# Attention with TensorE in double steps, and its last unit moved into the output projection

**Profiler page.** The page is one execution under the profiler, slowest core; times in us unless marked ns, Lnnn a source line. Parts: engine busy times, 40 slices in busy tenths (PEclk is TensorE's granted clock), DMA queues, the critical chain, the costliest instruction groups (busy, mean ns, idle before and its releaser), DMA issues. The chain is left out here.

```text
span 1194.9 us, 21362 instructions
## 1 busy us (share of the span) xinstructions
PE 1082.0 (91%) x7552; PEld 767.5 (64%) x7552; DVE 876.7 (73%) x1888; ACT 656.3 (55%) x1125; POOL 91.9 (8%) x75
## 2 busy tenths in 40 slices
PE   6999998899999999999999999799999977669518
PEld 5878876566666666666666666467888853346317
DVE  5854435899888888988888889554743436579998
ACT  4332211788888888888888888521221236346314
POOL 1211102100000000000000000000022105600000
PEclk9999999899999999999999999899999999879859
DMA  8368886522222122222221221364240000000003
GB/s 337 124 228 297 279 218 224 221 58 63 67 67 53 38 46 66 66 63 65 66 57 32 47 68 45 124 238 121 89 158 1 0 13 0 1 1 1 1 0 141
DMA packets 55568, 112.95 MB, mean 95 GB/s; under 512 B 7724, under 2 KB 21164, under 8 KB 55388
## 3 DMA queue, kind: packets, MB, share of 16 engines
q1 hardware_dynamic: 55452, 112.26, 30.4%
q0 software_dynamic: 64, 0.00, 0.0%
HBM read 83.99 MB, written 27.26 MB: 93 GB/s over the span
## 5 line engine op out<-in xcount | busy, mean ns | idle before, releaser
L763 ACT ACTIVATE XS<-XS,b_mins 128x1024 f32<-128x1024 f32 x256 | 294.9, 1152 | 87.1 <-DVE b_mins L809 82.8
L736 PEld LDWEIGHTS b_psT<-ident,XS 128*128 128x128 f32 x2048 | 235.2, 141 | 144.1 <-issue 101.3
L736 PE MATMUL b_psT<-ident,XS 128*128 128x128 f32 x2048 | 322.4, 281 | 0.9 <-DVE b_PT L818 0.2
L809 DVE CUSTOM_DVE_ANT_0 XS<-b_psS,b_mbias 128x1024 f32<-128x1024 f32 x256 | 312.0, 1219 | 1.7 <-PE b_psS L689 0.6
L818 DVE COPY b_PT<-b_psT 128x512 f32<-128x512 f32 x256 | 176.8, 691 | 54.8 <-PE b_psT L736 53.9
L689 PE MATMUL b_psS<-XTh 128*128 128x512 f32 x512 | 186.3, 446 | 6.6 <-PEq L102 5.5
L703 PE MATMUL b_psO<-b_PT,XTh 128*32 128x256 f32 x2048 | 161.8, 390 | 1.2 <-DVE b_PT L818 0.9
L771 ACT COPY b_PT<-b_psT 128x512 f32<-128x512 f32 x256 | 145.1, 567 | 12.0 <-PE b_psT L736 11.9
L689 PEld LDWEIGHTS b_psS<-XTh 128*128 128x128 f32 x512 | 78.4, 194 | 7.9 <-issue 5.9
L703 PEld LDWEIGHTS b_psO<-b_PT,XTh 128*32 128x32 f32 x2048 | 43.0, 108 | 41.7 <-issue 40.9
L1769 PE MATMUL e_psT<-e_XN,e_dg 128*128 x128 | 30.0, 399 | 39.2 <-DVE XR L2002 39.2
(11 more groups left out here) (229 smaller groups left out, 1634.8 us busy)
## 6 DMA issues: line engine op xcount, KB each, us to landing
XS<-in_ctx SPq DMA_DIRECT2D x16, 512.0 KB, 5.7
XTh<-QHd SPq DMA_DIRECT2D x32, 256.0 KB, 4.7
XTh<-QLd SPq DMA_DIRECT2D x32, 256.0 KB, 5.4
XS<-in_ctx_turned SPq DMA_DIRECT2D x8, 512.0 KB, 11.1
XS<-in_x SPq DMA_DIRECT2D x8, 512.0 KB, 10.4
a_wst<-in_L_xattn_w_q SPq DMA_DIRECT2D x8, 512.0 KB, 6.0
a_xn<-in_ctx_turned SPq DMA_DIRECT2D x8, 512.0 KB, 4.1
QHd<-a_oh SPq DMA_DIRECT2D x16, 256.0 KB, 5.2
```

Source lines behind the costliest of these rows:

```text
L736: last_t = pe.transpose(psT[:, kt, :], Pr[:, k % PR, kt * P:(kt + 1) * P], ident[:])
L763: act.activation(Pr[:, k % PR, :], Sc[:, k % 4, :], ACT.Exp, bias=mins[:, k % 4:k % 4 + 1], scale=-1.0, accum_out=sums[:, u, j:j + 1]).the ...
L809: dve.tensor_tensor_reduce(out=Sc[:, k % 4, :], in0=psS[:, k % 2, :], in1=mbias[:, qt, :], scale=1.0, scalar=3.4e38, op0=ALU.add, op1=ALU.min,
```

**Starting point.**

| what | value |
|---|---|
| time, median of 3 runs | 1198.23 us (1197.77 to 1199.48) |
| the profiled execution: its time / its span | 1196.66 us / 1194.9 us |
| busy share of the span: PE, DVE, ACT | 91%, 73%, 55% |
| transposes L736 that start from 319.9 to 757.9 us | 1648 (206 steps of 8) |
| DVE L809, mask and minimum | x256, 1219 ns each |
| DVE L823 / L830, once for each group | 0.24 us / 0.68 us |
| DVE L818, the last copy of turned probabilities | 758.20 us, lasts 0.69 us |
| ACT L1129, the first instruction of the projection on ScalarE | 768.10 us, lasts 1.06 us |
| PE L1067, the first matmul of the projection | 771.69 us |
| granted TensorE clock, 320 to 820 us | 0.99 of full speed |

**Reference program.**

```python
def reference(x, ctx_4096, mask_SxS2_bk0, ...):       # x (2, 512, 1024), ctx (2, 1024, 1024)
    x = x + _L0_xattn_ref(_layernorm(x), ctx_4096, ctx_4096, w_q, w_k, w_v, w_out, mask)
    x = x + _L0_ffn_ref(_layernorm(x), ...)             # x @ W_eff.T + b_base, W_eff = W_base + low-rank update
    x = x + _L1_xattn_ref(_layernorm(x), ctx_4096, ...) # quantised matmul
    return x + _L1_ffn_ref(_layernorm(x), ...)          # four streams, Sinkhorn mixing

def _L0_xattn_ref(q, k, v, w_q, w_k, w_v, w_out, mask): # 32 heads of 32 in 8 groups of 4
    query, key, value = q @ w_q.T, k @ w_k.T, v @ w_v.T # a group's 4 heads share its keys and values
    scores = jnp.einsum('bghnd,bgsd->bghns', query, key) / D_HEAD ** 0.5
    scores = jnp.where(mask, scores, jnp.finfo(scores.dtype).min)
    attention = jax.nn.softmax(scores, axis=-1)
    out = jnp.einsum('bghns,bgsd->bghnd', attention, value)
    return out.transpose(0, 3, 1, 2, 4).reshape(b, n, D_MODEL) @ w_out.T
```

**Change tried.** In the loop of the attention TensorE takes two steps at a time: the scores of k+2 and k+3, all eight transposes of k, two key tiles, all eight transposes of k+1. The other engines keep their order. The last unit's key tiles, reciprocals, spreading, normalisation and store move to stage C (class LastUnit), the key tiles ahead of the first projected tile, the rest between its parts. The DMAs that stage C begins with wait for the last key tile. Buffers are placed anew so that stage C's first writes leave the last unit's buffers alone.

```diff
+class LastUnit:
+    def weigh(self, pe):
+        STEPS, UQ = QT * HPG, 2 * P
+        for f in range(2):
+            pe.wait_ge(self.kept[f], BG * STEPS)
+        for kt in range(NK):
+            for h in range(HPG):
+                last = pe.matmul(self.psO[h * DH:(h + 1) * DH, 1, UQ:2 * UQ], self.Vs[:, 1, kt, :],
+                                 self.PT[:, 1, kt, h, :], start=(kt == 0), stop=(kt == NK - 1))
+        last.then_inc(self.weighed, 1)
+    def spread(self, pe, ident):
+        pe.wait_ge(self.rec_ready, BG)
+        pe.wait_ge(self.O_kept, BG)
...
+    def keep_O(self, act):
+        act.wait_ge(self.weighed, BG * 2)
+        act.wait_ge(self.AO_ready, BG - 1)
+        act.copy(self.Os[:], self.psO[:, 1, :]).then_inc(self.O_kept, 1)
+    def normalise(self, dve):
+        dve.wait_ge(self.spread_done, BG)
+        dve.wait_ge(self.stored[1], 16 * (BG // 2))
+        dve.tensor_tensor(self.AOs[:, 1, :], self.psO[:, 1, :], self.Os[:], ALU.mult).then_inc(self.AO_ready, 1)
+    def store(self, sp, AOd):
+        sp.wait_ge(self.AO_ready, BG)
+        sp.dma_start(AOd[BG - 1], self.AOs[:, 1, :]).then_inc(self.stored[1], 16)
+    def wait_stores(self, engine):
+        engine.wait_ge(self.stored[0], 16 * (BG // 2))
+        engine.wait_ge(self.stored[1], 16 * (BG // 2) + 16)
...
 # stage_b, SyncE
-            for u in range(2):
-                store(BG - 2 + u, u)
-            sp.wait_ge(stored[0], 16 * (BG // 2))
-            sp.wait_ge(stored[1], 16 * (BG // 2) + 16)
+            store(BG - 2, 0)
...
 # stage_b, TensorE
+            def turn(it, k, first):
+                pe.wait_ge(probs, it * BODY + (k + 1))
+                for f in range(2):
+                    if not (first and k == 0):
+                        pe.wait_ge(kept[f], it * BODY + k)
+                    for kt in range(NK)[PARTS[f]]:
+                        last_t = pe.transpose(psT[:, kt, :], Pr[:, k % PR, kt * P:(kt + 1) * P], ident[:])
+                    last_t.then_inc(turned[f], 1)
             def body(it, first=False, last=False):
-                for k in range(BODY):
-                    u, j = divmod(k, STEPS)
-
-                    if not (last and k + 2 >= BODY):
-                        pe.wait_ge(masked, it * BODY + (k + 1))
-                        if k + 2 < BODY:
-                            score(it, k + 2)
-                        else:
-                            score(it + 1, k + 2 - BODY)
-                    pe.wait_ge(probs, it * BODY + (k + 1))
-                    for f in range(2):
-                        if f == 1 and not (first and k < UNIT):
+                for k0 in range(0, BODY, 2):
+                    u, j = divmod(k0, STEPS)
+                    if not (last and k0 + 2 >= BODY):
+                        for k in (k0, k0 + 1):
+                            pe.wait_ge(masked, it * BODY + (k + 1))
+                            if k + 2 < BODY:
+                                score(it, k + 2)
+                            else:
+                                score(it + 1, k + 2 - BODY)
+                    turn(it, k0, first)
+                    if not (first and k0 < UNIT):
+                        for k in (k0, k0 + 1):
                             weigh(it, k, first)
-                        if not (first and k == 0):
-                            pe.wait_ge(kept[f], it * BODY + k)
-                        for kt in range(NK)[PARTS[f]]:
-                            last_t = pe.transpose(psT[:, kt, :], Pr[:, k % PR, kt * P:(kt + 1) * P], ident[:])
-                        last_t.then_inc(turned[f], 1)
-                        if f == 0 and j == UNIT + 3 and not (first and u == 0):
-                            spread_rec(it * 2 + (u - 1), 1 - u)
+                    if j == UNIT + 2 and not (first and u == 0):
+                        spread_rec(it * 2 + (u - 1), 1 - u)
+                    turn(it, k0 + 1, first)
...
-            for k in range(UNIT):
-                weigh(BG // 2, k)
-            spread_rec(BG - 1, 1)
...
 # stage_c
+        KEEP_AT, SPREAD_AT, NORMALISE_AT = 2, 1, 4
...
         def _(sp):
+            sp.wait_ge(end.weighed, BG * 2)
             sp.dma_start(fr[:], fourier.rearrange("(p t) n -> p t n", t=KT)).then_inc(fr_in, 16)
...
             sp.dma_start(enc[R0:RANK, :], enc1).then_inc(low_in, 16)
+            end.store(sp, AOd)
             sp.wait_ge(op_split, 1)
             early.load_attention(sp, AOd, 2)
...
+                    if k == SPREAD_AT:
+                        end.spread(pe, ident)
...
+            end.weigh(pe)
             first_layer()
...
                 act.activation(WOh[:, k, :], XR[:, k, :], ACT.Copy).then_inc(wo_hi, 1)
+                if k == KEEP_AT:
+                    end.keep_O(act)
...
                 lo_part(WOl[:, k, :], XR[:, k, :], WOh[:, k, :], wo_hi, k + 1, wo_split)
+                if k == NORMALISE_AT:
+                    end.normalise(dve)
             attention_lo(1)
+            end.wait_stores(dve)
             coefficients()
```

More of the change, by code:

```diff
@@ L592, in _, with __init__, sem, take @@
                                    ).then_inc(q_scaled, 1)
-def stage_b(nc, ident, hand, QHd, QLd, KHd, KLd, Vd, AOd, early, start_early_loads):
+class LastUnit:
+    def __init__(self, stack, nc):
+        def sem(name):
+            return stack.enter_context(nc.semaphore(name))
+        self.kept = [sem(f"b_kept{f}") for f in range(2)]
+        self.weighed = sem("b_weighed")
+        self.rec_ready = sem("b_rec")
+        self.spread_done = sem("b_spread")
+        self.O_kept = sem("b_Okept")
+        self.AO_ready = sem("b_AO")
+        self.stored = [sem(f"b_stored{u}") for u in range(2)]
+    def take(self, PT, Vs, rec, sums, Os, AOs, psO):
+        self.PT, self.Vs, self.rec, self.sums, self.Os, self.AOs, self.psO = PT, Vs, rec, sums, Os, AOs, psO
+    def weigh(self, pe):
[10 more added lines that the diff above has]
+        pe.wait_ge(self.O_kept, BG)
+        for qt in range(QT):
+            for h in range(HPG):
+                one = self.rec[:, 1, qt * HPG + h:qt * HPG + h + 1].to_broadcast([P, DH])
+                last = pe.matmul(self.psO[h * DH:(h + 1) * DH, 1, qt * P:(qt + 1) * P], one, ident[:],
+                                 start=True, stop=True)
+        last.then_inc(self.spread_done, 1)
+    def keep_O(self, act):
+        act.wait_ge(self.weighed, BG * 2)
+        act.wait_ge(self.AO_ready, BG - 1)
+        act.copy(self.Os[:], self.psO[:, 1, :]).then_inc(self.O_kept, 1)
+    def reciprocals(self, dve):
+        dve.reciprocal(self.rec[:, 1, :], self.sums[:, 1, :]).then_inc(self.rec_ready, 1)
+    def normalise(self, dve):
[8 more added lines that the diff above has]
+        engine.wait_ge(self.stored[1], 16 * (BG // 2) + 16)
@@ L601, in stage_b @@
+def stage_b(nc, ident, hand, QHd, QLd, KHd, KLd, Vd, AOd, early, start_early_loads, end):
     with ExitStack() as stack:
@@ L614, in stage_b @@
         PARTS = (slice(0, NK // 2), slice(NK // 2, NK))
+        mins = sb("b_mins", [P, 4])
+        sums = sb("b_sums", [P, 2, STEPS])
+        rec = sb("b_rec", [P, 2, STEPS])
+        Os = sb("b_Os", [P, S])
+        AOs = sb("b_AOs", [P, 2, S])
         mbias = sb("b_mbias", [P, QT, S2], BF16)
@@ L619, in stage_b @@
         PT = sb("b_PT", [P, 2, NK, HPG, UQ])
[L620 to L624, removed]
         psS = stack.enter_context(nc.psum_tensor("b_psS", [P, 2, S2], F32))
@@ L628, in stage_b @@
         psO = stack.enter_context(nc.psum_tensor("b_psO", [P, 2, S], F32))
+        end.take(PT, Vs, rec, sums, Os, AOs, psO)
         mbias_first = sem("b_mbias_first")
@@ L638, in stage_b @@
         turned = [sem(f"b_turned{f}") for f in range(2)]
[L639 to L645, removed]
+        kept, weighed, rec_ready, spread, O_kept = end.kept, end.weighed, end.rec_ready, end.spread_done, end.O_kept
+        AO_ready, stored = end.AO_ready, end.stored
         block = stack.enter_context(nc.Block())
@@ L795, in _ @@
             body(BG // 2 - 1, last=True)
-            keep_O(BG - 1, 1)
         @block.vector
@@ L855, in _ @@
             body(BG // 2 - 1, last=True)
-            reciprocals(BG - 1, 1)
-            normalise(BG - 1, 1, 16 * (BG // 2))
+            dve.wait_ge(probs, BG * STEPS)
+            end.reciprocals(dve)
         @block.gpsimd
@@ L895, with __init__ @@
 class QuantLoads:
-    def __init__(self, nc, stack):
-        self.WOh = stack.enter_context(nc.sbuf_tensor("WOh", [P, KT, D], F32R))
+    def __init__(self, nc, stack, right):
+        self.WOh = right.enter_context(nc.sbuf_tensor("WOh", [P, KT, D], F32R, side="right"))
         self.q2 = self.WOh[:].bitcast(BF16).rearrange("p k (a n) -> p (k a) n", a=2)
@@ L913, in stage_c @@
 def stage_c(nc, ident, XR, rstd, nmr, early, late, x, W_base, b_base, AOd, quant, Q2d, enc0, enc1, coefs0, coefs1, mask0,
-            mask1, fourier):
+            mask1, fourier, end):
     with ExitStack() as stack:
@@ L925, in sem, with sb_right @@
```

(28 more changed lines are left out.)

**Estimate beforehand.** TensorE was taken to bound the attention, with VectorE close behind and the bound after the change. 1198.2 - 33 (double steps) - 8 (moved last unit) = 1157 us, range 1147 to 1172.

**Effect.** Faster: a run takes 3.4% less time than it did.

The kernel after takes 1156.95 us (median of 4 runs, 1156.01 to 1158.46) against 1198.0 us of the kernel before on the same chip: a ratio of 0.966, 95% interval 0.9645 to 0.9675. The profiled execution took 1156.01 us, its span is 1154.2 us, against 1194.9.

The account below looks back on a forecast made before the run.

Parts of the forecast that it names:

- TensorE's new time: In the attention: the double step saves TensorE 0.4 us, so two steps need 3.75 us instead of 4.14.
- VectorE becomes the bound: In the attention's double step: VectorE needs 3.82 us for two steps against TensorE's 3.75, so it sets the pace.
- No wait that counts: In the attention's new order: no wait seems longer than its slack, including scores of k+3 waiting for the mask of k+1.
- unseen waits: In the attention: of 38 us computed gain only 33 is taken, to allow for waits the prediction doesn't see.
- the lockstep: In the attention: VectorE waits for eight transposes, TensorE for the second mask; 0.1 us more a step, 1216 us; slower: 0.05.
- The last unit: At the attention's end: its key tiles, normalisation and store run beside casts TensorE waits for anyway, saving about 8 us.
- the DMAs that start later have slack: At the start of stage C: DMAs delayed by the moved last unit have time to spare; no cost is put on them.

**Why the prediction was right, and where it was not.**

**The main cause.** The kernel became 41 us faster, as forecast (1157 us forecast, 1156.95 measured), because TensorE bounds the attention and its double step has fewer changes from one kind of matmul to another. A pair of steps fell from 4.14 to 3.82 us. The double steps alone took the kernel from 1196.3 to 1160.5 us, 35.8 of the 41 us. Within a run of one kind two score matmuls take 0.44 us, eight transposes 0.87 and a key tile 0.43, in all 1.74 us: a single step of 2.07 us spent 0.33 us on changes, a pair of double steps of 3.82 us spends 0.34, so one set of changes in two is gone. That the transposes standing together are not what helps was shown by single steps with eight transposes in a row, which have as many changes as before: 2.10 us a step against 2.07, and 1197.1 us for the kernel against 1190.8 with split transposes and the last unit moved. The double step is the only order that was run with fewer changes and no new wait in the steady pair, and why a change costs time isn't shown.

The hit on 1157 is in part luck: the attention gave 36 us where 33 were forecast, the last unit 5.5 where 8 were, and the two misses cancel.

**TensorE's new time was nearly right.** Forecast were 0.4 us less for a pair, 0.15 from the second tile and 0.12 each from the scores and the transposes; measured are 0.13, 0.12 and 0.07, in all 0.32. Only the transposes were over-priced. The first four of a step took 0.53 us and the second four 0.41, and the 0.12 between them was taken as saved once in a pair. But four transposes added within a run take 0.43 to 0.44 us (eight take 0.96 ahead of tiles and 0.85 ahead of scores), not 0.41.

The Trainium skill (TensorE: Matmul & The Clock Gate, Step-by-step: what each phase is for) says that back-to-back matmuls overlap one's drain with the next one's fill, so that a stream costs only its columns, 216 ns for 512. The trace agrees for the scores: two more score matmuls added 0.44 us, 0.22 each. By that page's stream price alone the order of the kinds would not matter; at three of the four changes the rows show about 0.1 us more.

**"VectorE becomes the bound" was the step that failed.** The prediction gave VectorE 2 x 1.91 = 3.82 us for a pair and TensorE 3.75. The 3.82 measured is TensorE's, and that both numbers are 3.82 is chance. With a quarter of most of VectorE's copies left out, 32 us in all, the kernel took 1154.5 us, only 2.4 less; with every second key tile taken from TensorE, it took 1124.5, 32.5 less. The mistake was to add VectorE's durations: in the kernel after its copy starts at 601.75 us and the mask at 602.36, 0.61 us later, though the copy lasts 0.69. From start to start a mask takes 1.14 and a copy 0.61 to 0.65 when nothing is waited for, 3.5 to 3.6 us for a pair. A bound is summed from starts.

**No wait that counts: right for a steady pair, and with less room than it seemed.** VectorE's waits fell (54.8 to 34.7 us before its copies). The prediction came to 38 us for the attention and took 5 off for unseen waits; 36.0 came. But the lockstep that the prediction named as the way to 1216 us (VectorE waits for transposes, TensorE for the second mask) is real in a neighbouring order. With only the scores paired the kernel took 1209.8 us, with VectorE idle 0.68 us before a copy and the four score matmuls 0.34 us longer. With only the tiles paired it took 1223.7, as TensorE waits for VectorE's copy of the step before; that is slower than before the change. In the double step each eight transposes have two tiles or four score matmuls behind them, in which the buffer is emptied.

**The last unit: right in kind, 8 us forecast, 5.5 measured.** Alone it took the kernel from 1196.3 to 1190.8 us. The stretch from the last transpose to the low-rank product (of two thin matrices, from which the feed-forward weights are updated) did shrink by 9.8 us. The step that failed is "the DMAs that start later have slack". They wait for the last key tile: the first is issued at 727.88 us, 3.66 us after ScalarE begins stage C (before 0.25 us ahead of that), while TensorE reaches the product 1.3 us sooner after that begin. x's load takes 14.2 us in both kernels, but VectorE gets past it 5.7 us after the product starts instead of 0.8; and the chain from the product by way of ScalarE, VectorE and six small DMAs to the first weight update ends later, so that TensorE waits 5.40 us instead of 2.27. Moving ScalarE's part of that chain forward alone left the wait at 5.1 us and the time at 1156.1. That the late loads are the cause fits all traces but wasn't tried by loading earlier. Slightly faster matmuls of the projection (median 0.389 us instead of 0.397) made up part of that wait: from the product to the last residual of the projection (VectorE's addition of its result to x) it is 2.4 us more than before.

A further 2.4 us is lost between that residual and the last one of the feed-forward layer (93.3 us before, 95.7 after, the same instructions at a granted clock of 1.00). That is not chance of one execution: its matmuls take 94.2 us from first to last start in all eight profiled kernels that have the last unit moved, and 91.8 in the two that don't. So the prediction put at nothing a cost that comes with the move, and 9.8 - 2.4 - 2.4 = 5.0 us are left, near the 5.5 measured. The move also placed stage C's buffers anew; whether that sets the pace wasn't tried.

**What to carry to other kernels.**

When TensorE is the bound and alternates short bursts of different kinds, price each change from start to start in the timeline, and group the kinds; but check for each single PSUM buffer that the work behind its burst is as long as the other engine needs to come to it and empty it, or the grouping costs more than it saves (here 1209.8 and 1223.7 us against 1157). Compute an engine's need from the distance of its starts where it waits for nothing, not from durations. When a tail is moved into the next stage, look at which loads wait for it, at the longest serial chain that hangs on them, and at the pace of the stage's own instructions.

**What the runs showed of the hardware.**

A change from one kind of matmul to another cost, at a granted clock of 0.99 to 1.00: scores to transposes 0.12 to 0.13 us, transposes to key tiles 0.09 to 0.12, key tiles to transposes or to scores 0.13 to 0.14, transposes to scores nothing. They are differences of starts. Two scores take 0.56 us ahead of transposes, and two more add 0.44. Four more transposes add 0.43 to 0.44; a run of four takes 0.53 ahead of a tile and 0.41 ahead of scores, eight take 0.96 and 0.85. One tile takes 0.57, a second behind it adds 0.44, and in the last unit's run of eight a tile takes 0.43.

The projection's first matmuls ran at half clock in the kernel before, after TensorE's pause, and don't any more. The stretches (us; then busy time of PE, PEld, DVE, ACT, POOL, the granted clock, the DMA share, GB/s), of before and then of after:

```profile
765.00:771.60 6.60, 0.00 (x0) 0.00 (x0) 2.73 (x4) 3.50 (x4) 0.10 (x1) 0.58 0.59 199
771.70:775.70 4.00, 4.00 (x10) 3.14 (x11) 4.00 (x4) 4.00 (x6) 0.00 (x0) 0.50 0.99 426
```

```profile
724.20:727.80 3.60, 3.60 (x64) 2.34 (x65) 2.49 (x3) 3.58 (x4) 0.00 (x0) 1.00 0.02 5
727.90:730.70 2.80, 2.80 (x12) 2.06 (x12) 2.80 (x3) 2.80 (x5) 0.10 (x1) 1.00 0.70 199
```

Before, TensorE had nothing from 764.6 to 771.7 us and then got 1.2 of 2.4 GHz (0.50) for 4 us: ten matmuls in 4.0 us. After, the key tiles fill the pause and twelve run in 2.8 us at 2.4 GHz. At the pace of the ten, twelve would take 4.8 us, so this is about 2 of the 9.8 us, and the prediction didn't count it.
